# A four-layer graph network: destination buckets by size, and two node layers moved into the edge stages

## Chip, cores and metric

One NeuronCore of a Trainium2 chip runs the whole program. The metric is the device time of one execution in microseconds. Engines: PE (TensorE), DVE (VectorE), ACT (ScalarE), POOL (GpSimd), SP (SyncE); "L679" is line 679 of the kernel before.

## What is computed

6250 nodes with 128 features, 106,250 edges sorted by destination. Four layers follow each other, each with `x = layernorm(x + layer(x))`: an attention layer, an edge MLP, a continuous filter and a gated layer. The two that the change touches, cut to what matters:

```python
# layer 1, edge MLP
h = relu(concat(x[src], x[dst], edge_attr_32) @ W1.T + b1)
agg = segment_sum(h @ W2.T + b2, dst)
y = x + relu(agg @ Wu.T + bu)
x = layernorm(x + (layernorm(y) * gamma + beta))
# layer 2, filter
h1 = x @ lin1.T
W = ssp(edge_attr_50 @ w0.T + b0) @ w2.T + b2          # ssp(v) = softplus(v) - log 2
agg = segment_sum(c[:, None] * W * h1[src], dst)       # c: a cosine cutoff of edge_weight
x = layernorm(x + (ssp((h1 + agg) @ lin2.T + lin2_b) @ lin.T + lin_b))
```

## The kernel before

**Tiles and buckets.** 128 consecutive nodes are a bucket; there are NB = 49, and one more (NT = 50) takes what is padding. The edges of a bucket are cut into tiles of 128. There are 880 tiles (TILES), four to a batch (U = 4), 220 batches (BATCHES). Which bucket a tile adds to is data (`c.bucket_d`), made on the chip by `stage_lists` and loaded into registers; in this kernel the tiles of bucket 0 come first, then those of bucket 1, and so on. `acc`, `x` and other node arrays lie whole in SBUF as [128, 50, 128].

**An edge stage** (`stage_edges`, layer 1 or 2) is one block in which each engine runs its own queue in order, a step per batch, and semaphores tie them. POOL issues one indirect DMA per tile, that gathers the 128 source rows from a table in DRAM into `ring` (four batches deep, L679 in `gather_rows`); the slot of batch k is free when DVE has made the message of batch k - 4 (`freed`). SP loads edge attributes and, in layer 1, local row numbers, and writes a filler into `rows_by_src`. PE multiplies (`hidden`), DVE adds or multiplies the gathered rows to a message (L1332 in layer 1, L1337 in layer 2; layer 2 also has the softplus sum L1343 and four masks L1312 per batch), ACT applies relu or the parts of a softplus, PE sums the messages of a tile by a one-hot mask (`total`, L1231), DVE adds the result to its bucket in `acc` (L710). Later parts of a batch run at a lag of 1 to 4 steps. In layer 1 DVE also ranks the edges by source, 4 instructions for each of 49 buckets, spread over 196 steps.

**Node layers** run between the edge stages as stages of their own. A `sweep` takes the 50 buckets in turn: POOL copies (L499), PE transposes (L508), ACT copies (L530), PE multiplies (L520), DVE or ACT takes the product. `norm_stage` works on five pieces of ten buckets. After layer 1's edge stage come the sweep `l1out`, a norm with affine part and a second norm (with seven gathers of slots on POOL behind it); then layer 2 loads its weights (L1388) and runs the sweep `l2in`, which writes the table for the next gathers. After layer 2's edge stage come a sum of 6400 columns, the sweep `l2mid`, a softplus in pieces, the sweep `l2out` and a norm; then the gated layer loads its weights and its first stage starts. Each stage ends before the next begins.

Of the kernel before, what the change touches and what calls it, by code (L numbers as in the profile page):

```python
# [25 lines left out]
SP_ENGINE = mybir.EngineType.SP  # L26

P = 128
# [50 lines left out]
RANKS0 = B1_0 + NT * F  # L79
SPOTS0 = B1_0 + NT * F  # L80
# [80 lines left out]
def stage_setup(nc, c, t):  # L161

    with ExitStack() as ctx:
# [25 lines left out]
        def _(sp):  # L189
# [5 lines left out]
            sp.wait_ge(cleared, 1)  # L195
# [26 lines left out]
        def _(dve):  # L222
            dve.memset(c.x[:, N // P:NT, :], 0.0).then_inc(cleared, 1)
            dve.wait_ge(ints, 2)
# [7 lines left out]
def stage_lists(nc, c, t):  # L232
# [4 lines left out]
    with ExitStack() as ctx:  # L237
# [10 lines left out]
        slot0 = sb("li_slot0", [NB, NB], F32)  # L248
        own = sb("li_own", [P, NB], F32)
# [18 lines left out]
            "dends", "dstarts", "dfirst", "cols", "dbucket", "sends", "sstarts", "sfirst", "sbucket", "base",  # L268
# [3 lines left out]
        def _(dve):  # L272
# [9 lines left out]
            def tiles_of(side):  # L282
# [10 lines left out]
                done(dve.tensor_scalar(s[:, 3:4], s[:, 3:4], 1.0, None, ALU.max), side + "tiles")  # L293
                dve.wait_ge(m, M[side + "first"])
# [22 lines left out]
            for k in range(JC):  # L317
                q = min(P, TILES - k * P)
                done(dve.tensor_scalar(bucket_c[0:q, k:k + 1], psc[0:q, k:k + 1], -float(P), None, ALU.mult))
            for h in range(2):  # L320
# [3 lines left out]
                done(dve.tensor_copy(bucket_f[:, at], psb[:, h, 0:half]))  # L324
            done(dve.tensor_scalar(c.edge0, mask[32:33, :], float(E - 1), None, ALU.min))
            done(dve.tensor_copy(c.bucket_d, bucket_f[0:1, :]), "dused")

# [79 lines left out]
        def _(pe):  # L407
# [7 lines left out]
            for side in "ds":  # L415
                s = small[side]
                if side == "s":
                    pe.wait_ge(v, V["dused"])
# [4 lines left out]
                mark(pe.matmul(ps[0:NB, 2:3], c.before[0:NB, 0:NB], s[0:NB, 3:4], start=True, stop=True), side + "first")  # L423
# [8 lines left out]
                pe.wait_ge(v, V[side + "past"])  # L432
                for h in range(2):
                    ins = pe.matmul(psb[:, h, 0:half], c.ones[0:NB, :], past[0:NB, h * half:(h + 1) * half], start=True, stop=True)
                if side == "d":
                    for k in range(JC):
                        q = min(P, TILES - k * P)
                        ins = pe.matmul(psc[0:q, k:k + 1], past[0:NB, k * P:k * P + q], c.ones[0:NB, 0:1], start=True, stop=True)
# [247 lines left out]
def loaded_values(nc, row, k, engine, top):  # L686
# [3 lines left out]
        skip_runtime_bounds_check_because="the vector engine made them within these bounds")[1]  # L690

# [405 lines left out]
def stage_edges(nc, c, name, table, acc, buckets, local, layer):  # L1097
# [5 lines left out]
    with ExitStack() as ctx:  # L1103
# [15 lines left out]
        if layer == 1:  # L1119
# [5 lines left out]
            sources, ranked, slotted = sem("sources"), sem("ranked"), sem("slotted")  # L1125
        if layer == 2:
            by_tile = arena(c, SPOTS0, [JC, P])
            slot, high7, high9, wrong, row = (arena(c, B2_0 + n * TILES, [TILES]) for n in range(5))
            whole, shifted = (arena(c, B2_0 + n * TILES, [TILES], I32) for n in range(5, 7))
            pslot, spotted, numbered = pb("pslot", [P, 2, 512]), sem("spotted"), sem("numbered")  # L1130
            pt = pb("pt", [P, 2, U, P])
# [12 lines left out]
        @block.gpsimd  # L1144
        def _(pool):
            gather_rows(pool, c, table, ring, arrived, [(freed, 1)])

        @block.sync
        def _(sp):
            def step(k, i, r):  # L1150
                e0 = loaded_values(nc, c.edge0, k, SP_ENGINE, E - 1)

# [7 lines left out]
                if layer == 1:  # L1160
                    if is_first(k):
                        sp.wait_ge(start, 3)
# [11 lines left out]
        def _(act):  # L1174
# [19 lines left out]
            if layer == 2:  # L1194
                act.preload_act_table_set("natural_log_exp_and_others")
# [749 lines left out]
```

## Time and profile before

| | us |
|---|---|
| median of 3 runs | 6846.93 |
| lowest and highest | 6846.22, 6861.16 |
| the profiled execution | 6854.0 |
| its span, first to last instruction | 6852.3 |

The span and the busy times are of the profiled execution. Busy times of engines overlap. A matmul's end is modelled. "Idle before" is the time in which an engine did nothing ahead of an instruction, and the name behind it is what ended it; "issue" is time in which the profile shows nothing that it waited for.

### The profile page before, as it was taken

What the parts mean: (1) busy time and instruction counts of PE and PEld (TensorE: products, weight loads), DVE (VectorE), ACT (ScalarE), POOL (GpSimd) and SP (SyncE); (2) the same over time, 40 slices, a digit from 0 to 9 for tenths busy, and PEclk for the clock granted to TensorE, in tenths of its full rate; (3) what the DMA queues carried; (4) which work ended last, traced back from release to release, by engine and by line L of the source; (5) the groups of instructions that cost most, each with busy time, mean ns of one, the idle gap of its engine ahead of it and who ended that gap; (6) DMA issues with size and microseconds to landing.
All of it is one profiled execution on the core that took longest, in us unless ns stands there. A gap on an engine that the chain in (4) does not pass through costs nothing. (4 is left out here: it accounts for less than half of the span.)

```text
span 6852.3 us, 86541 instructions
## 1 busy us (share of the span) xinstructions
PE 4094.1 (60%) x20096; PEld 3327.7 (49%) x20096; DVE 3814.7 (56%) x10334; ACT 2050.5 (30%) x4691; POOL 4696.1 (69%) x5009
## 2 busy tenths in 40 slices
PE   4467666626666666368888886334334355555556
PEld 4466555525555555345555555333333255555544
DVE  7777777775666666665555555110111165555555
ACT  2588888722111111144444444111111000000003
POOL 1677777625777777567777774677777777777741
PEclk7677888758888888767777776555555577777768
DMA  3344444504444444322222222322222233333330
GB/s 92 109 131 130 135 130 130 112 19 121 132 131 134 133 135 137 43 65 69 69 69 70 69 69 19 93 77 76 76 77 76 61 104 102 101 103 103 103 50 19
DMA packets 469091, 629.73 MB, mean 92 GB/s; under 512 B 117872, under 2 KB 324329, under 8 KB 468597
## 3 DMA queue, kind: packets, MB, share of 16 engines
q0 software_dynamic: 155776, 345.75, 19.4%
q1 hardware_dynamic: 312822, 278.45, 15.0%
q8 instruction: 182, 2.98, 0.2%
q14 instruction: 311, 2.55, 0.1%
HBM read 485.92 MB, written 141.12 MB: 92 GB/s over the span
## 5 line engine op out<-in xcount | busy, mean ns | idle before, releaser
L679 POOL DMA_INDIRECT e_ring<-table,gather_i x1760 | 1843.6, 1047 | 553.3 <-issue 544.5
L1611 POOL DMA_INDIRECT rows_by_src<-rs_out,key x880 | 865.9, 984 | 325.4 <-issue 263.2
L679 POOL DMA_INDIRECT at_ring<-keys_values,gather_i x880 | 864.3, 982 | 302.1 <-issue 234.3
L679 POOL DMA_INDIRECT bw_ring_f<-table,gather_i x880 | 875.0, 994 | 274.2 <-issue 267.0
L1586 PE MATMUL rs_ph<-nodes,rs_hot_t 128*128 x1760 | 451.3, 438 | 710.8 <-ACT rs_out L1598 659.1
L1586 PEld LDWEIGHTS rs_ph<-nodes,rs_hot_t 128*128 128x128 f32 x1760 | 388.8, 325 | 773.2 <-issue 773.2
L1231 PE MATMUL e_pa<-e_msg,e_hot 128*128 128x128 f32 x3520 | 608.7, 328 | 175.2 <-DVE e_msg L1337 166.0
L1575 DVE TENSOR_SCALAR rs_hot_t<-rs_rows,part 128x512 f32<-128x512 bf16 x220 | 114.7, 522 | 990.7 <-PE rs_ph L1586 975.5
L1231 PEld LDWEIGHTS e_pa<-e_msg,e_hot 128*128 128x128 f32 x3520 | 556.2, 240 | 208.0 <-DVE e_msg L1337 198.8
L1656 PE MATMUL bw_paf<-bw_ring_f,bw_hot_f 128*128 128x128 f32 x1760 | 358.4, 368 | 488.5 <-issue 393.8
L1656 PEld LDWEIGHTS bw_paf<-bw_ring_f,bw_hot_f 128*128 128x128 f32 x1760 | 309.1, 264 | 532.0 <-issue 426.8
L1212 PE MATMUL e_ph<-l_w1e_by_tile,e_attr 128*128 128x512 f32 x440 | 302.4, 775 | 425.5 <-DVE e_tmp L1332 413.8
L710 DVE TENSOR_TENSOR arena<-arena,e_pa 128x128 f32 x1760 | 494.6, 281 | 76.3 <-PE e_pa L1231 34.2
L841 PE MATMUL at_pa<-at_msg,at_hot 128*128 128x145 f32 x1760 | 379.4, 375 | 240.4 <-DVE at_msg L1041 236.9
L710 DVE TENSOR_TENSOR arena<-arena,bw_paf 128x128 f32 x880 | 252.2, 287 | 445.4 <-PE bw_paf L1656 442.8
L1192 ACT ACTIVATE e_msg<-e_tmp 128x512 f32<-128x512 f32 x220 | 138.6, 630 | 1084.0 <-DVE e_tmp L1332 1080.0
L841 PEld LDWEIGHTS at_pa<-at_msg,at_hot 128*128 128x128 f32 x1760 | 319.3, 252 | 290.6 <-DVE at_msg L1041 288.9
L1824 ACT ACTIVATE ga_xt<-ga_pt 128x384 f32<-128x384 f32 x50 | 24.6, 492 | 1305.1 <-PE ga_pt L1806 1305.1
L1337 DVE TENSOR_TENSOR e_msg<-e_ph,e_ring 128x512 f32<-128x512 f32 x220 | 152.2, 692 | 444.9 <-issue 202.2
L1332 DVE TENSOR_TENSOR e_tmp<-e_ph,e_ring 128x512 f32<-128x512 f32 x220 | 151.9, 691 | 396.3 <-issue 307.7
L1214 PEld LDWEIGHTS e_ph<-arena,e_hot_t 128*128 128x128 f32 x1760 | 300.3, 242 | 143.7 <-issue 143.7
L1654 PE MATMUL bw_par<-bw_ring_r,bw_hot_r 128*128 128x129 f32 x1760 | 337.2, 355 | 48.7 <-DVE bw_hot_r L1673 46.7
(407 smaller groups left out, 9407.7 us busy)
## 6 DMA issues: line engine op xcount, KB each, us to landing
rows_by_src<-e_filler SPq DMA_DIRECT2D x220, 260.0 KB
bw_ring_r<-rows_by_src SPq DMA_DIRECT2D x220, 260.0 KB
at_rows<-local_rows SPq DMA_DIRECT2D x220, 128.0 KB, 3.5
e_ring<-table,gather_i POOLq DMA_INDIRECT x1760
e_rows<-local_rows SPq DMA_DIRECT2D x220, 128.0 KB
rs_rows<-local_rows SPq DMA_DIRECT2D x220, 128.0 KB, 3.2
e_attr<-edge_attr SPq DMA_DIRECT2D x880, 25.0 KB
at_ring<-keys_values,gather_i POOLq DMA_INDIRECT x880
```

The lines of the kernel that those rows point to most:

```text
L679: pool.indirect_dma_start(ring[:, r, u, :], None, table, bass.IndirectOffsetOnAxis(index, 0)).then_inc(arrived[r], 16)
L710: self.dve.tensor_tensor(to, to, self.psum[:, u, 0:self.width], ALU.add).then_inc(self.added, 1)
L841: ins = pe.matmul(pa[:, u, 0:C_END], hot[:, q, u, :], msg[:, q, u, :], start=True, stop=True)
L1212: pe.matmul(ph[:, q, :, :].rearrange("p u f -> p (u f)"), attr[:, r, :], c.w["w1e_by_tile"][:, :], start=True, stop=False)
L1214: ins = pe.matmul(ph[:, q, u, :], hot_t[:, r, u, :], c.by_dst[:, bass.ds(which[u], 1), :].rearrange("p one f -> p (one f)"), start=False, ...
L1231: ins = pe.matmul(pa[:, q, u, :], hot[:, r, u, :], msg[:, q, u, :], start=True, stop=True)
L1332: dve.tensor_tensor(tmp[:, q, :, :], ph[:, q, :, :], ring[:, r, :, :], ALU.add).then_inc(first, 1)
L1337: dve.tensor_tensor(msg[:, q, :, :], ph[:, q, :, :], ring[:, r, :, :], ALU.mult).then_inc(sent, 1)
L1586: ins = pe.matmul(ph[:, q, u, :], hot_t[:, r, u, :], c.x[:, bass.ds(which[u], 1), :].rearrange("p one f -> p (one f)"), start=True, stop=True)
L1611: pool.indirect_dma_start(table, bass.IndirectOffsetOnAxis(place, 0), out[:, r, u, :], None, bounds_check=SLOTS - 1, oob_is_err=False).the ...
L1654: ins = pe.matmul(to[:, 0:F + 1], lhs, ring[1][:, r, u, 0:F + 1], start=True, stop=True)
L1656: ins = pe.matmul(to[:, 0:F], lhs, ring[0][:, r, u, :], start=True, stop=True)
```

## The change

1. `stage_lists` puts the buckets in ascending order of their number of tiles (ties by number): a comparison of every bucket with every other gives each its place; `c.order` keeps the bucket at each place. Since small buckets come first, the first n + 1 of them never need more than (n + 1) x 880 / 49 tiles, so the batch in which the n-th is complete at the latest is a constant (`BUCKET_ENDS`), one per 4 or 5 batches.
2. `stage_edges` runs the node layers of a bucket behind its last batch, in the same queues, at lags of 4 to 17 steps. The number of the bucket is loaded from `c.order` into a register. The inverse root of a norm is now `exp(-0.5 ln(var + eps))` on ACT, with moments from bn_stats and bn_aggr on DVE. Layer 1 also computes `h1 = x @ lin1` for the filter and stores it, through `keep`, to a DRAM table of its own (`filter_rows`).
3. The sweeps `l1out`, `l2in`, `l2mid`, `l2out`, the norms `norm1`, `norm2`, the sum and the softplus stage are gone. The filter's weights are loaded ahead of the edge MLP layer. The seven gathers of slots come behind POOL's last gather in layer 1, and the slots are written at batch 204 and not at the end.

```diff
+BUCKET_ENDS = [(-(-(n + 1) * TILES // NB) - 1) // U for n in range(NB)]
+BUCKET_AT = {k: n for n, k in enumerate(BUCKET_ENDS)}
...
+def bucket_in_turn(nc, c, n, engine):
+    return nc.values_load_multi_w_load_instructions(
+        c.order[:, n:n + 1], engines=(engine,), min_val=0, max_val=NB - 1, ...)[1][0]
...
 # stage_lists, vector and tensor
+                    done(dve.tensor_scalar(slot0[:, :], c.ident[0:NB, 0:NB], s[:, 3:4], None, ALU.mult), "dtiles_on")
+                    done(dve.tensor_scalar(less[:, :], ps[0:NB, 128:128 + NB], s[:, 3:4], None, ALU.is_gt))
+                    done(dve.scalar_tensor_tensor(out=tied[:, :], in0=ps[0:NB, 128:128 + NB], scalar=s[:, 3:4], in1=c.before[0:NB, 0:NB],
+                                                  op0=ALU.is_equal, op1=ALU.mult))
+                    done(dve.tensor_tensor(less[:, :], less[:, :], tied[:, :], ALU.add), "dless")
...
+            done(dve.tensor_copy(s[:, 7:8], ps[0:NB, 3:4]))
+            done(dve.tensor_scalar(places[:, :], c.j[0:NB, 0:NB], s[:, 7:8], None, ALU.is_equal))
+            done(dve.tensor_scalar(s[:, 7:8], c.part[0:NB, :], -float(NB), None, ALU.add))
+            done(dve.tensor_scalar(name49[:, :], c.ones[0:NB, :], s[:, 7:8], None, ALU.mult), "names")
...
+            done(dve.tensor_copy(c.order, psc[96:97, 64:64 + NB]), "ordered")
...
 # stage_edges, sync
+                at = bucket_in_turn(nc, c, n, SP_ENGINE)
+                sp.wait_ge(kept, n + 1)
+                sp.dma_start(next_rows[bass.ds(at, 1), :, :]..., keep[:, n % 3, :]).then_inc(row_sent[n % 3], 16)
...
+                if layer == 1 and k >= 17:
+                    send_row(k - 17)
...
 # scalar: copy_sums, copy_nodes, copy_soft and keep_rows are copies out of PSUM
+            def inverse_root(n, had, of, to, count):
+                act.wait_ge(had, n + 1)
+                act.activation(to[:, 0:1], of[:, 1:2], ACT.Ln, bias=c.eps[:, 0:1]).then_inc(rooted, 1)
+                act.wait_ge(rooted, count + 1)
+                act.activation(to[:, 1:2], to[:, 0:1], ACT.Exp, scale=-0.5).then_inc(rooted, 1)
...
+            staggered(act, BATCHES, R, {
+                1: [(2, relu), (6, copy_sums), (8, first_root), (9, second_root), (12, copy_nodes), (14, keep_rows)],
+                2: [(6, copy_sums), (13, copy_soft), (1, softplus), (8, soften_nodes), (15, last_root)]}[layer])
...
 # tensor: turn_* are transpositions, update, mix, end a bias and a product, project a product
+            nodes = {1: [(5, turn_sums), (7, update), (11, turn_nodes), (13, project)],
+                     2: [(5, turn_sums), (7, mix), (12, turn_soft), (14, end)]}[layer]
...
 # vector
+            def update_nodes(n):
+                at = bucket_in_turn(nc, c, n, DVE_ENGINE)
+                dve.tensor_tensor(plus[:, :], of_bucket(c.x, at), c.w["beta"][:, :], ALU.add)
+                dve.wait_ge(updated, n + 1)
+                dve.scalar_tensor_tensor(out=mid[:, :], in0=c.w["b_both"][:, :], scalar=c.count[:, bass.ds(at, 1)], in1=pn[:, 1, 0:F], ...)
+                dve.scalar_tensor_tensor(out=y[:, :], in0=mid[:, :], scalar=0.0, in1=of_bucket(c.x, at), op0=ALU.max, op1=ALU.add)
+                dve.bn_stats(stat[:, 0, :], y[:, :])
+                dve.bn_aggr(mean[:, 0, :], stat[:, 0, :]).then_inc(moments, 1)
+            def scale_nodes(n):
+                dve.wait_ge(rooted, 4 * n + 2)
+                dve.scalar_tensor_tensor(out=t[:, :], in0=y[:, :], scalar=mean[:, 0, 0:1], in1=c.w["gamma"][:, :], ...)
+                dve.scalar_tensor_tensor(out=z[:, :], in0=t[:, :], scalar=root[:, 0, 1:2], in1=plus[:, :], ...)
+                dve.bn_stats(stat[:, 1, :], z[:, :])
+                dve.bn_aggr(mean[:, 1, :], stat[:, 1, :]).then_inc(moments2, 1)
+            def renew_nodes(n):
+                dve.wait_ge(rooted, 4 * n + 4 if layer == 1 else 2 * n + 2)
+                if layer == 1:
+                    dve.tensor_scalar(x_new[:, :], of[:, :], mv[:, 0:1], rs[:, 1:2], ALU.subtract, ALU.mult).then_inc(renewed, 1)
+                dve.tensor_scalar(of_bucket(c.x, at), of[:, :], mv[:, 0:1], rs[:, 1:2], ALU.subtract, ALU.mult).then_inc(renewed, 1)
+            def hold_rows(n):
+                dve.tensor_copy(of_bucket(h1, at), keep[:, n % 3, :]).then_inc(held, 1)
+            def join_sums(n):
+                if layer == 1:
+                    dve.tensor_copy(sums[:, :], of_bucket(acc, at)).then_inc(joined, 1)
+                if layer == 2:
+                    dve.tensor_tensor(sums[:, :], of_bucket(acc, at), of_bucket(h1, at), ALU.add).then_inc(joined, 1)
+            def round_off(n):
+                dve.scalar_tensor_tensor(out=node_soft[:, :], in0=node_pos[:, :], scalar=-LOG2, in1=node_t[:, :], ...)
+            def end_nodes(n):
+                dve.tensor_tensor(y[:, :], pn[:, 1, P:P + F], of_bucket(c.x, at), ALU.add)
+                dve.bn_stats(stat[:, :], y[:, :])
+                dve.bn_aggr(mean[:, :], stat[:, :]).then_inc(moments, 1)
+            node_steps = {1: [(4, join_sums), (8, update_nodes), (9, scale_nodes), (10, renew_nodes), (15, hold_rows)],
+                          2: [(4, join_sums), (9, round_off), (15, end_nodes), (16, renew_nodes)]}[layer]
...
+            for k in range(BATCHES, BATCHES + 17):
                 step(k, k // R, k % R)
...
-        sweep(nc, c, "l1out", ...)
-        norm_stage(nc, c, "norm1", y, mid, small, ..., behind=lambda pool: gather_spots(pool, c))
...
-        sweep(nc, c, "l2in", ...)
         stage_edges(nc, c, "e2_", ...)
-        vector_scalar_stage(nc, c, "l2sum", ...)
-        sweep(nc, c, "l2mid", ...)
-        piece_stage(nc, c, "l2soft", ...)
-        sweep(nc, c, "l2out", ...)
-        norm_stage(nc, c, "norm2", z, h1, small)
```

## Rows read from the trace of the kernel before

**Rows 1.** The page, part 1: busy time, share of the span, instructions.

```profile
PE 4094.1 (60%) x20096; PEld 3327.7 (49%) x20096; DVE 3814.7 (56%) x10334; ACT 2050.5 (30%) x4691; POOL 4696.1 (69%) x5009
```

**Rows 2.** Stretches: busy PE, PEld, DVE, ACT, POOL; PE's clock, DMA share, GB/s.

```profile
1601.00:2825.00 1224.00, 788.99 (x3960) 617.15 (x3960) 787.25 (x1742) 138.65 (x220) 930.69 (x880) 0.83 0.51 132
...
2825.00:2985.00 160.00, 50.95 (x355) 44.31 (x356) 118.50 (x180) 50.74 (x171) 75.65 (x118) 0.66 0.09 26
...
2985.00:4181.00 1196.00, 1020.72 (x4184) 700.71 (x4182) 709.39 (x2217) 551.39 (x881) 912.52 (x880) 0.73 0.28 68
...
4181.00:4293.00 112.00, 50.89 (x400) 48.19 (x400) 76.20 (x146) 53.81 (x126) 28.66 (x100) 0.71 0.00 1
...
3000.00:3012.00 12.00, 12.00 (x65) 8.94 (x64) 8.83 (x29) 7.74 (x13) 9.26 (x10) 0.84 0.31 87
```

**Rows 3.** POOL's groups, inside the MLP stage and the filter stage: busy, mean ns.

```profile
L679 POOL DMA_INDIRECT e_ring<-table,gather_i x655 | 700.4, 1069 | 199.7 <-issue 199.7
...
L679 POOL DMA_INDIRECT e_ring<-table,gather_i x524 | 540.5, 1031 | 159.8 <-issue 159.8
```

**Rows 4.** Order of time, from the last adds of the MLP stage to the filter: start, duration.

```profile
2822.93 1.58 DVE L710 TENSOR_TENSOR arena<-arena,e_pa 128x128 f32 x4 [0.46 <-PE e_pa L1231]
...
2938.34 7.04 DVE L639 TENSOR_TENSOR nodes<-arena,small 128x1280 f32<-128x1280 f32 x5
...
2946.47 0.36 SPq L1388 DMA_DIRECT2D l_mlp_w<-L_mlp_w  x1
...
2950.95 1.70 POOL L499 COPY l2in_fixed<-nodes 128x128 f32<-128x128 f32 x7 [19.66 <-POOLq L1382]
...
2984.63 0.97 POOL L679 DMA_INDIRECT e_ring<-table,gather_i  x1 [8.51 <-POOLq L478]
```

**Rows 5.** The same, from the last gather of the filter to the gated layer.

```profile
4164.52 0.94 POOL L679 DMA_INDIRECT e_ring<-table,gather_i  x1 [0.30 <-issue]
...
4179.37 1.57 DVE L710 TENSOR_TENSOR arena<-arena,e_pa 128x128 f32 x4 [0.79 <-PE e_pa L1231]
...
4290.57 1.49 DVE L639 TENSOR_TENSOR nodes<-arena,small 128x1280 f32<-128x1280 f32 x1
...
4293.23 0.37 SPq L1388 DMA_DIRECT2D l_w_in<-L_w_in  x1
```

**Rows 6.** The first bucket of the sweep l1out.

```profile
2825.36 0.95 PE L508 MATMUL l1out_pt<-ident,l1out_fixed 128*128 128x128 f32 x3 [2.58 <-POOL l1out_fixed L499]
...
2827.07 0.35 DVE L1505 SCALAR_TENSOR_TENSOR arena<-l_b_both,count,l1out_po 128x128 f32<-128x128 f32 x1 [2.56 <-PE l1out_po L520]
```

**Rows 7.** DVE at the start of the filter stage; two messages lie between these.

```profile
3003.38 0.69 DVE L1337 TENSOR_TENSOR e_msg<-e_ph,e_ring 128x512 f32<-128x512 f32 x1
...
3014.00 0.69 DVE L1337 TENSOR_TENSOR e_msg<-e_ph,e_ring 128x512 f32<-128x512 f32 x1
```

**Rows 8.** POOL and DVE in the middle of the filter stage.

```profile
3501.15 0.94 POOL L679 DMA_INDIRECT e_ring<-table,gather_i  x1 [0.30 <-issue]
...
3501.22 0.34 DVE L1312 TENSOR_SCALAR e_hot<-j,local_d,cutoff 128x128 f32<-128x128 f32 x1
...
3502.19 0.69 DVE L1343 SCALAR_TENSOR_TENSOR e_soft<-e_pos,e_tmp 128x512 f32<-128x512 f32 x1
...
3502.40 1.30 POOL L679 DMA_INDIRECT e_ring<-table,gather_i  x1 [0.30 <-issue]
...
3505.33 0.69 DVE L1337 TENSOR_TENSOR e_msg<-e_ph,e_ring 128x512 f32<-128x512 f32 x1 [2.25 <-issue]
```

**Rows 9.** POOL and DVE around two conversions of 880 columns.

```profile
3012.67 0.61 DVE L1278 CAST arena<-arena 128x880 int32<-128x880 f32 x1
...
3012.71 1.99 POOL L679 DMA_INDIRECT e_ring<-table,gather_i  x1 [0.30 <-issue]
...
3016.26 0.94 POOL L679 DMA_INDIRECT e_ring<-table,gather_i  x1 [0.30 <-issue]
...
3016.27 0.63 DVE L1280 TENSOR_SCALAR arena<-arena 128x880 int32<-128x880 int32 x1
```

More of the change, by code:

```diff
@@ L690, in loaded_values, with of_bucket @@
         skip_runtime_bounds_check_because="the vector engine made them within these bounds")[1]
+def bucket_in_turn(nc, c, n, engine):
+    return nc.values_load_multi_w_load_instructions(
+        c.order[:, n:n + 1], engines=(engine,), min_val=0, max_val=NB - 1,
+        skip_runtime_bounds_check_because="the vector engine made them within these bounds")[1][0]
+def of_bucket(whole, at, a=0, b=None):
+    return whole[:, bass.ds(at, 1), a:b if b else whole.shape[2]].rearrange("p one f -> p (one f)")
 class Adds:
@@ new lines, in inverse_root, with first_root @@
+            def inverse_root(n, had, of, to, count):
[3 more added lines that the diff above has]
+                act.activation(to[:, 1:2], to[:, 0:1], ACT.Exp, scale=-0.5).then_inc(rooted, 1)
+            def first_root(k, i, r):
+                n = BUCKET_AT.get(k)
+                if n is not None:
+                    inverse_root(n, moments, mean[:, 0, :], root[:, 0, :], 4 * n)
@@ new lines, in second_root, with copy_nodes @@
+            def second_root(k, i, r):
+                n = BUCKET_AT.get(k)
+                if n is not None:
+                    inverse_root(n, moments2, mean[:, 1, :], root[:, 1, :], 4 * n + 2)
+            def copy_nodes(k, i, r):
+                n = BUCKET_AT.get(k)
+                if n is None:
+                    return
+                act.wait_ge(turned_x, n + 1)
+                at_least(act, projected, n, None)
+                act.activation(x_t[:, :], pn[:, 2, 0:P], ACT.Copy).then_inc(copied_x, 1)
@@ new lines, in copy_soft, with last_root @@
+            def copy_soft(k, i, r):
+                n = BUCKET_AT.get(k)
+                if n is None:
+                    return
+                act.wait_ge(turned_s, n + 1)
+                at_least(act, ended, n, None)
+                act.activation(soft_t[:, :], pn[:, 0, P:2 * P], ACT.Copy).then_inc(copied_s, 1)
+            def last_root(k, i, r):
+                n = BUCKET_AT.get(k)
+                if n is not None:
+                    inverse_root(n, moments, mean, root, 2 * n)
+            act.preload_act_table_set("natural_log_exp_and_others")
@@ L1232, in total, with turn_sums @@
                 ins.then_inc(summed, 1)
+            def turn_sums(k, i, r):
+                n = BUCKET_AT.get(k)
+                if n is None:
+                    return
+                pe.wait_ge(joined, n + 1)
+                if layer == 2:
+                    pe.wait_ge(numbered, 2)
+                    at_least(pe, copied_s, n - 1, None)
+                at_least(pe, copied_t, n, None)
+                pe.transpose(pn[:, 0, 0:P], sums[:, :], c.ident[:, :]).then_inc(summed_t if layer == 1 else joined_t, 1)
@@ L1365, in step @@
                     number(k - R)
+                for lag, part in node_steps:
+                    if k - lag in BUCKET_AT:
+                        part(BUCKET_AT[k - lag])
             rounds(dve, BATCHES, R, step, peeled=2)
-            for k in range(BATCHES, BATCHES + add_lag):
+            for k in range(BATCHES, BATCHES + 17):
                 step(k, k // R, k % R)
@@ L1507, in edge_mlp_layer @@
-        norm_stage(nc, c, "norm1", y, mid, small,
-                   first=[("v", lambda e, at: e.scalar_tensor_tensor(out=y[:, at, :], in0=mid[:, at, :], scalar=0.0, in1=c.x[:, at, :], op0=ALU.max, op1=ALU.add))],
-                   affine=(c.w["gamma"][:, :], c.w["beta"][:, :]), plus=arena(c, ACC0, [NT, F]), behind=lambda pool: gather_spots(pool, c))
-def gather_spots(pool, c):
-    spotted = c.semaphore("l1_spotted")
-    by_tile, table = arena(c, SPOTS0, [JC, P]), c.slots.rearrange("(e one) -> e one", one=1)
-    for k in range(JC):
-        pool.indirect_dma_start(by_tile[:, k, :], None, table, bass.IndirectOffsetOnAxis(c.cols_i[:, k:k + 1], 0)).then_inc(spotted, 16)
-    pool.wait_ge(spotted, 16 * JC)
@@ L1898, in gnn_kernel @@
         c.clear_semaphores()
[L1899 to L1901 removed]
+        with ExitStack() as middle:
+            load_weights(nc, c, middle, t, "l2", natural=[(n, "L2_" + n) for n in ("mlp_w0", "mlp_b0", "mlp_w2", "lin1", "lin2", "lin")])
+            edge_mlp_layer(nc, c, t, small)
+            c.clear_semaphores()
+            filter_layer(nc, c)
         c.clear_semaphores()
```

246 lines of the change are left out of this document (192 added, 54 removed).

## The prediction

> **What bounds the kernel now.** I read the page first, then the busy time by stage, the groups of POOL in each edge stage, and the order of time at the borders of the stages. On the page POOL is the busiest engine with 69% [rows 1]; the stretches say where. In the edge stage of the MLP (1601 to 2825 us) and that of the filter (2985 to 4181) POOL is at 76% by its own busy time while DVE is at 64% and 59% [rows 2]. POOL's group shows what its rest is: 655 gathers of 1069 ns with 199.7 us idle, 0.305 us ahead of each, all of it "issue"; 524 of 1031 ns and the same 0.305 us in the filter [rows 3]. No semaphore holds it. A gather costs 1.37 us and 1.34 us, a stage has 880, and 880 times that is the stage: about 1200 and 1180 us. So both edge stages are as long as POOL needs to issue their gathers, and whatever the other engines do inside them is free while it doesn't reach POOL.
>
> Between the edge stages POOL issues no edge gather. After the last add of the MLP stage ends (2822.93 + 1.58 = 2824.5) the node layers run, and the first filter gather starts at 2984.6: 160.1 us. After the last add of the filter (4180.9) the node layers run until 4292.1 and the weights of the gated layer are asked for at 4293.2: 112.3 us [rows 4, 5]. In these two stretches DVE, PE and ACT are busy at 74%, 32%, 32% and at 68%, 45%, 48% [rows 2]: small layers one after the other. They are what the change can remove.
>
> **What goes.** The sweep after the MLP, its norm, the filter's input sweep, the sum, the two sweeps, the softplus and the norm of the filter. Of the first 160.1 us the loading of the filter's weights (2946.47 to 2950.95, 4.5 us) only moves ahead of the MLP layer, so 155.6 can go; of the second all 112.3 can.
>
> **What comes back as a tail.** The last bucket ends with the last batch, so its node chain runs behind the last add. One transposition, copy, product and evacuation took 1.7 us (2825.36 to 2827.07) and the DVE instruction behind it 0.35 [rows 6]. The MLP chain of one bucket is that hop (1.7 and the copy ahead, 0.3), five more DVE instructions to the moments (1.5), a root of two short ACT instructions (0.6), four DVE ones (1.3), a second root (0.6), the new rows (0.3), a second such hop (2.0) and a DMA to DRAM that has to land (3): 11 us. ACT takes its parts in order, and the last bucket's first copy is queued behind the second root of the bucket before, which is 4 us late itself: 15 us. The filter's chain is two hops, four short ACT instructions, two sets of DVE instructions and a root: 7 us, and 3 for the bucket ahead: 10 us. Clearing semaphores costs 1.1 us at each border (4292.06 to 4293.23), as now, and entry to the filter's first gather about 1. Gain of the first stretch 155.6 - 17 = 139, of the second 112.3 - 11 = 101, together 240 us.
>
> **What the moved work costs inside.** 49 buckets in 220 batches is one per 4.49 batches, 24.5 us in the MLP stage and 24.0 in the filter. DVE has 1.99 us per batch free in the MLP stage ((1224 - 787.25) / 220), 8.9 per bucket [rows 2]; I count 13 new instructions per bucket, eleven of up to 0.35 us, near 4.0, up to 1 for waits of one on another, and four loads of the bucket's number. It fits. bn_stats and bn_aggr are in no row: not under 0.07 and not over 0.35 us each by the nearest rows; I take 0.3 and 0.2. In the filter DVE gets 1.6 us of 9.9. PE looks the fullest there, 1020.7 of 1196 us [rows 2], so 0.8 us per batch or 3.6 per bucket free, against two hops' matmuls, 2.3 us. Another row shows what it can do: when the filter stage starts, DVE is late by its memset, and then the messages L1337 come at 3003.38 and 3014.00, three batches later, 3.54 us each [rows 7]. In that stretch PE is busy all 12.00 of 12 us, so 3.5 us is what PE needs for a batch where POOL offers one in 5.4, at a granted PE clock of 0.84 there against 0.73 over the stage, both means between the two levels, 0.5 (1.2 GHz) and 1.0 (2.4 GHz) [rows 2]. At 0.73 it would be 4.1, and with 0.5 us of node work per batch 4.6: still under 5.4.
>
> **The slack of the ring.** A wait of DVE reaches POOL only when the ring of four batches is empty. The last gather of a batch ended at 3503.70 and its message started at 3505.33 [rows 8]: POOL wants that slot back three batches (16.1 us) after the gather ended, the message ends 2.3 us after it, so 13.8 us are left. The new waits (ACT on the moments, PE on the joined sums, SP on the kept row) sit in the lag steps of the same queues. Behind the waiting ACT instruction are relu and softplus; behind SP's wait the attributes of a batch that PE needs four batches later. The worst that I can count is one batch, 5.4 us, under 13.8. I cost them at nothing; if the cover were gone it would be up to 5 us per bucket, 250 us a stage. SP's 50 more stores of 64 KB are one each 24 us against a DMA share of 0.51 [rows 2]: nothing.
>
> **DVE against POOL.** This is what I expect to be given back. Undisturbed gathers take 0.94 us; one takes 1.30 while DVE runs the softplus sum L1343, two SBUF inputs of 512 columns [rows 8], and the mean excess in the filter is (1031 - 940) x 4 = 0.36 us per batch, which has one such instruction. Beside a CAST of 880 columns, 0.61 us, a gather took 1.99 us, 1.05 too many; beside the integer shift of 0.63 us right after it none was lost [rows 9]. The masks L1312 of 128 columns, 0.34 us each, lie on gathers that took 0.94 [rows 8]. New per bucket: in the MLP stage four instructions with two SBUF inputs, two copies and two scalings within SBUF; in the filter two with two inputs and one scaling. By columns: 0.36 x 128/512 = 0.09 for a two-input one, 1.05 x 128/880 = 0.15 for a copy, 0 for a scaling as L1312: 0.66 and 0.18 us per bucket, 32 + 9 = 41 us. By duration: 0.36/0.69 x 0.35 = 0.18, 1.05/0.61 x 0.25 = 0.43, and 0.15 for a scaling: 1.9 and 0.5, 93 + 25 = 118 us. The least is nothing, if all are as harmless as L1312. I take 50, near the columns, because the nearest rows in size are those of L1312.
>
> The Trainium skill (SBUF — State Buffer, "SBUF: two separate sides") says that VectorE in a 2-port perf mode or with two SBUF inputs and GpSimd hold their common port pair exclusively for a whole instruction, and that this starves the descriptors of a gather. The CAST and L1343 agree with it; the shift doesn't show it. Read so, with whole instructions, it is rival C below and the sum would be near 6740; by the columns it is 6661.
>
> **Lists.** The order of the buckets costs some nine tiny DVE instructions and three PE ones in a stage where each waits for the one before: 3 to 6 us, I take 4. More padding or other gathers it doesn't make: the same 880 tiles.
>
> **The sum.** 240 - 50 - 4 = 186 us. The profiled execution took 6854.0 us (span 6852.3); less 186 is 6668. It is 7.1 above the median 6846.93, so for the median 6661.
>
> **Rivals.** (A) As above, POOL stays the bound and gives back some 50 us: 6661; chance 0.55. (B) Short DVE instructions don't disturb POOL at all: 240 - 4 = 236 us, 6611; 0.17. L1312 speaks for it, the CAST against. (C) Each new instruction that reads or writes only SBUF holds a gather for its whole duration: 4 x 0.35 + 2 x 0.25 + 2 x 0.34 = 2.6 us per bucket in the MLP stage and 2 x 0.35 + 0.34 = 1.0 in the filter, of which 0.94/1.25, three quarters, meet a gather: 132 us instead of 50, 6743; with the 118 us by duration 6729; 0.2. (D) Slower: the in-order waits of DVE, ACT and PE couple, so that each bucket's node chain stands in the edge pipeline. To lose 240 us over 98 buckets POOL must stand 2.5 us per bucket after the slack is used, for which the node steps must hold DVE for 8.9 + 2.5 = 11.4 us per bucket, about twice my count of 5 to 7. From there it decides; with waits of one batch per bucket, 5 us, the time would be 6661 + 98 x 5 = 7150, and less where part is hidden. The 3.54 us speak against it; 0.05. (E) Part of that: POOL stands now and then, and the gain shrinks to 20 to 60 us, 6790 to 6827; 0.03.
>
> **Range.** From (B) with shorter tails, 6600, to the upper end of the by-duration price, 6745: it leaves out D, E and what of C lies above. The likeliest case alone is 6635 to 6695. A change within 0.3% (21 us) is what a measurement of this kernel can't tell from none. Faster by more 0.94, within 0.01, slower 0.05.
>
> **What would show it.** Right: the first filter gather comes 15 to 20 us after the last add of the MLP stage, the gated weights 9 to 13 after the filter's; POOL's idle before a gather is 0.305 us with only "issue"; its mean gather grows from 1069 to about 1115 and from 1031 to about 1042 ns (each 10 ns is 8.8 us per stage). If they stay it is B, if they grow by 110 ns in the MLP stage and 40 in the filter it is C. Wrong altogether if POOL waits for DVE's L1332 or L1337, or if the tails are over 30 us. PE's clock may rise in the filter stage; it pays nothing while POOL is the bound.

## The result and the profile after

The changed kernel takes 6575.55 us, median of 8 runs (6573.24 to 6581.26), against 6847.02 for the kernel before in the same session: ratio 0.9601, 95% interval 0.959 to 0.9611, 271.5 us less. The forecast was 6661 with 6600 to 6745, a gain of 186. So the direction was right and the size wrong: the time lies below the low end. Its profiled execution has a span of 6585.0 us, 267.3 less than before, and this is where they went:

| piece (profiled spans) | before | after | difference | forecast |
|---|---|---|---|---|
| first gather of the MLP stage starts at | 1601.6 | 1607.6 | +6.0 | +8.5 (lists 4, weights 4.5) |
| start to start of its gathers, ns, x880 | 1362.6 | 1362.8 | +0.2 | +40 |
| its last gather's end to the filter's first gather | 184.3 | 43.4 | -140.9 | -143.1 |
| start to start of the filter's gathers, ns, x880 | 1342.3 | 1301.0 | -36.3 | +10 |
| the filter's last gather's end to the gated weights | 127.8 | 30.0 | -97.8 | -101 |
| all behind it | | | +1.5 | 0 |

Both borders and the start came out within 4 us each. What missed are the two terms inside the stages.

Line numbers from here on are those of the kernel whose trace is shown, so L679 before is L711 after. The page after, part 1 (busy time, share of the span, instructions; [rows 1] before):

```profile
PE 4000.9 (61%) x20087; PEld 3261.6 (50%) x20087; DVE 3868.3 (59%) x10949; ACT 2096.3 (32%) x5131; POOL 4565.4 (69%) x4799
```

POOL is still the busiest. Its gathers, grouped in the MLP stage and in the filter stage (busy us, mean ns, idle before and what ended it; [rows 3] before):

```profile
L711 POOL DMA_INDIRECT e_ring<-table,gather_i x880 | 930.9, 1058 | 276.8 <-issue 267.0 <-POOLq L1772 8.9 <-DVE e_tmp L1550 0.9
...
L711 POOL DMA_INDIRECT e_ring<-filter_rows,gather_i x880 | 876.5, 996 | 302.1 <-issue 267.6 <-POOLq L137 34.2 <-DVE e_msg L1555 0.3
```

[rows 3] are stretches inside the stages; over all 880 gathers the means before are 1058 and 1037 ns. 267 us of "issue" are 0.30 us ahead of each, as before; the rest of the idle time is the border ahead of the first gather. The 0.9 us that the line puts down to L1550 are three of these usual gaps of 0.30 us. So POOL stays the bound and never waits for the ring: the node steps cost it no wait, and 168 us more DVE work in the MLP stage (955.72 us busy here, 1250 us long, against 787.25 in 1224 in [rows 2]) left its gathers where they were:

```profile
1600.00:2850.00 1250.00, 831.70 (x4338) 651.10 (x4337) 955.72 (x2387) 216.44 (x575) 938.07 (x888) 0.85 0.52 133
...
2849.00:4013.00 1164.00, 988.34 (x4564) 699.35 (x4564) 785.14 (x2496) 624.04 (x1260) 876.54 (x880) 0.79 0.29 70
```

(Stretches: length, busy PE, PEld, DVE, ACT, POOL, granted clock, DMA share, GB/s.) The granted clock rose from 0.73 to 0.79 in the filter stage, between the levels 1.2 and 2.4 GHz; while POOL is the bound that pays nothing.

The two tails, in order of time ([rows 4, 5] before). The last add of the MLP stage ends at 2833.5, and after the node chains of the last two buckets the filter's weights stage is entered; the filter's last add ends at 4012.9 and the gated weights are asked for at 4024.4:

```profile
2831.92 1.58 DVE L753 TENSOR_TENSOR arena<-arena,e_pa 128x128 f32 x4 [0.32 <-DVE arena L753]
...
2849.93 0.94 POOL L711 DMA_INDIRECT e_ring<-filter_rows,gather_i  x1 [34.19 <-POOLq L137]
```

```profile
4011.30 1.57 DVE L753 TENSOR_TENSOR arena<-arena,e_pa 128x128 f32 x4 [0.46 <-issue]
...
4024.44 0.37 SPq L1673 DMA_DIRECT2D l_w_in<-L_w_in  x1
```

The filter's first gather starts at 2849.93, 16.4 us behind the add where 17 were forecast; the second tail is 11.6 where 11 were. bn_stats takes 0.29 us and bn_aggr 0.18, as assumed (0.3, 0.2).

**Why the filter's gathers became shorter.** POOL and DVE in the middle of the filter stage after (start, duration; [rows 8] before):

```profile
3401.43 1.29 POOL L711 DMA_INDIRECT e_ring<-filter_rows,gather_i  x1 [0.30 <-issue]
...
3406.77 0.94 POOL L711 DMA_INDIRECT e_ring<-filter_rows,gather_i  x1 [0.30 <-issue]
```

```profile
3401.22 0.69 DVE L1561 SCALAR_TENSOR_TENSOR e_soft<-e_pos,e_tmp 128x512 f32<-128x512 f32 x1
...
3406.81 0.29 DVE L1608 TENSOR_TENSOR e_sums<-arena 128x128 f32 x1
3407.02 0.28 DVE L1613 SCALAR_TENSOR_TENSOR e_node_soft<-e_node_pos,e_node_t 128x128 f32<-128x128 f32 x1
3407.22 0.68 DVE L1561 SCALAR_TENSOR_TENSOR e_soft<-e_pos,e_tmp 128x512 f32<-128x512 f32 x1
```

The softplus sum L1561 (L1343 before) starts 0.21 us ahead of a gather in the first of these batches, and that gather takes 0.35 us more. In the second batch two node steps stand in front of it, it starts 0.45 us behind the gather's start, and the gather takes its 0.94.

All gathers, sorted by what DVE runs at their start, show the same in both traces. A gather that starts while DVE runs the softplus sum, the one-hot mask or the ranking's product or addition (each with two SBUF inputs) ends 0.818 us behind the end of that instruction (of the starts with more than 0.13 us left, 193 of 193 under L1343 and 96 of 99 under the mask before), with a spread of 0.002 to 0.004 us. Alone it takes 0.944, so it loses what is left of the instruction at its start, less 0.13 us. The ranking's scan, also with two SBUF inputs, holds its gathers to 0.752 us behind its end, and some instructions with one SBUF input hold too, though not every time, such as the turned mask L1542 (bf16 in, 512 columns) and the conversions. The messages L1332 and L1337, as long as the sum but with one input in PSUM, hold nothing, at none of 99 gather starts of the trace before that had more than 0.13 us of them left.

In the filter before, 207 gathers ended 0.818 us behind L1343, and they carry 80.5 of the 82.2 us of excess over 0.944; for 194 of them the sum was running at their start (68.5 us), and in 187 of these it was the fourth gather of a batch. After, 89 gathers ended so behind L1561, with 42.6 of 45.8 us; for 74 the sum was running.

The law isn't complete for the short node instructions in the filter. Of 21 gathers that started with more than 0.13 us left of L1608 (two SBUF inputs, 128 columns), 16 lost nothing.

In the MLP stage the excess is 100.0 us before and 100.2 after. All 128-column node instructions that were running at a gather's start add up to under 1 us there. The rest is a balance of what they moved: under the scan 51.5 to 48.6 us, under the turned mask 8.6 to 2.2, under the one-hot mask 23.5 to 25.8, under the ranking's addition 5.2 to 9.7. That it comes out at nothing is chance, as far as the traces show.

### The profile page after: what moved, and what is told of

It is laid out like the page before. It is cut to its first block and busy times, and to the rows that moved or that the text cites. A ratio compares the mean times of both kernels' runs of the same rounds, so it can differ in the third digit from the quotient of the medians.

```text
span 6585.0 us, 88567 instructions
## 1 busy us (share of the span) xinstructions
PE 4000.9 (61%) x20087; PEld 3261.6 (50%) x20087; DVE 3868.3 (59%) x10949; ACT 2096.3 (32%) x5131; POOL 4565.4 (69%) x4799
## 5 line engine op out<-in xcount | busy, mean ns | idle before, releaser
L711 POOL DMA_INDIRECT e_ring<-table,gather_i x880 | 930.9, 1058 | 276.8 <-issue 267.0
L711 POOL DMA_INDIRECT e_ring<-filter_rows,gather_i x880 | 876.5, 996 | 302.1 <-issue 267.6
L711 POOL DMA_INDIRECT at_ring<-keys_values,gather_i x880 | 865.6, 984 | 302.1 <-issue 237.6
L711 POOL DMA_INDIRECT bw_ring_f<-table,gather_i x880 | 875.7, 995 | 274.2 <-issue 267.3
L1382 PE MATMUL e_pa<-e_msg,e_hot 128*128 128x128 f32 x3520 | 585.0, 320 | 130.5 <-DVE e_msg L1555 129.4
L1382 PEld LDWEIGHTS e_pa<-e_msg,e_hot 128*128 128x128 f32 x3520 | 536.5, 233 | 156.6 <-DVE e_msg L1555 154.4
L1363 PE MATMUL e_ph<-l_w1e_by_tile,e_attr 128*128 128x512 f32 x440 | 288.0, 741 | 375.9 <-DVE e_tmp L1550 351.3
L884 PE MATMUL at_pa<-at_msg,at_hot 128*128 128x145 f32 x1760 | 365.8, 365 | 226.4 <-DVE at_msg L1084 225.7
L884 PEld LDWEIGHTS at_pa<-at_msg,at_hot 128*128 128x128 f32 x1760 | 305.6, 243 | 278.1 <-DVE at_msg L1084 275.9
L841 PE MATMUL at_pq<-arena,at_hot_t 128*128 x1760 | 336.5, 353 | 44.6 <-ACT at_hot_t L915 33.6
```

Of the source, the lines that this page charges most:

```text
L711: pool.indirect_dma_start(ring[:, r, u, :], None, table, bass.IndirectOffsetOnAxis(index, 0)).then_inc(arrived[r], 16)
L841: ins = pe.matmul(pq[:, q, u, 0:QW], hot_t[:, q, u, :], c.query[:, bass.ds(which[u], 1), :].rearrange("p one f -> p (one f)"), start=True, ...
L884: ins = pe.matmul(pa[:, u, 0:C_END], hot[:, q, u, :], msg[:, q, u, :], start=True, stop=True)
L1363: pe.matmul(ph[:, q, :, :].rearrange("p u f -> p (u f)"), attr[:, r, :], c.w["w1e_by_tile"][:, :], start=True, stop=False)
L1382: ins = pe.matmul(pa[:, q, u, :], hot[:, r, u, :], msg[:, q, u, :], start=True, stop=True)
```

## Experiments

**Theory 1:** a gather loses what is left, at its start, of a VectorE instruction that holds an SBUF port which, by this theory, VectorE shares with GpSimd; few new instructions lie on a start, and in the filter the node steps push the softplus sum off it. **Theory 2,** a rival for the filter's gain: the new order of the buckets itself. **Theory 3** came up with run 2. A further rival is the prediction's own price, by columns or by duration.

Each ratio is against the kernel before on the same chip (6857 to 6874 us there), from interleaved runs; the changed kernel has 0.9601, from the session of the result. "Excess" is the time of a stage's 880 gathers over 0.944 us each.

**1. order_only: the order of the buckets alone** (`stage_lists` of the changed kernel in the kernel before). 

> The kernel before with the new order of the buckets alone; all node layers stay stages of their own. Theory 1 (a DVE instruction holds a gather only if it is running when the gather starts, and in the kernel before the softplus sum L1343 stands at 194 of 220 such starts; the node instructions of the change move it away): the order changes nothing there, the filter's gathers stay at a mean of 1039 ns, the MLP's at 1060, and the time is 1 to 5 us above the kernel before for the longer lists. Theory 2 (the new order of the edges makes the filter's gathers cheaper): the mean falls to about 996 ns and the time by some 35 us.

Measured: 6859.90 us, ratio 1.0001 (0.9992 to 1.0011); excess in the filter 87.8 us. The order gives nothing.

**2 to 4. before_d05, before_d12, before_psum: the port by itself, in the kernel before.** Delay the softplus sum by a memset of 512 or 1344 columns, or take one of its SBUF inputs away:

```diff
+                    def late_soften():
+                        at_least(dve, idled, k - 2, None)
+                        dve.memset(idle[:, :], 0.0).then_inc(idled, 1)   # [P, 512] or [P, 1344]
+                        soften(*behind(k, i, r, 2))
```

> The kernel before with a memset of 512 columns (about 0.43 us) in front of the softplus sum in the filter stage. Theory 1: the sum now starts some 0.2 us behind the gather's start and ends ahead of the next one; its hits fall from 194 to under 40, the excess of the filter's gathers over 944 ns falls from 82 to some 20 us, and the time by 55 to 70 us although DVE has more to do. Theory 2 or contention over the whole duration: the same or slower, since the sum is as long as before and DVE is busier.

> The same with 1344 columns (about 1.15 us). Theory 1: the sum now runs across the start of the next gather, so most of the excess is back: 60 to 85 us of it, and a time within 25 us of the kernel before. If only the room or the spacing on DVE mattered, it would be as the short delay or better.

Both missed. With 512 columns 6928.58 us, ratio 1.0099 (1.0082 to 1.0116), excess 162.6 us, so 68 us slower where 55 to 70 less were expected; with 1344 columns 7095.89, ratio 1.0355 (1.0338 to 1.0373), excess 334, so 243 us slower where at most 25 were. Two lines of DVE from the first, and POOL's gather of the same moment, show why:

```profile
3408.35 0.48 DVE L1356 MEMSET e_idle<- 128x512 f32 x1
...
3408.76 0.62 DVE L1344 SCALAR_TENSOR_TENSOR e_soft<-e_pos,e_tmp 128x512 f32<-128x512 f32 x1
...
3408.45 1.74 POOL L679 DMA_INDIRECT e_ring<-table,gather_i  x1 [0.30 <-issue]
```

The gather starts during the memset, 0.31 us ahead of the sum, and yet ends at 3410.19, 0.81 behind the sum's end. All 123 gathers that started during the memset did so, 0.83 us lost each, and 58 more that started just ahead of it. With the long memset 157 gathers that started just ahead of it, 1.25 us before the sum on average, waited for the sum too, 1.7 us lost each. A memset alone holds nothing (four gathers under one of 6400 columns, 5.4 us, took 0.94 each). So here the hold begins before the sum does: the theory is that it begins when the sum is queued, that is handed to DVE while the memset still runs. That is theory 3. The trace doesn't record when an instruction is queued.

Run 4 takes one SBUF input away:

```diff
-            pos = sb("pos", [P, 2, U, P])
+            pos = pt        # in PSUM, and two waits that order its reuse
```

> The kernel before with one of the two inputs of the softplus sum in PSUM: ACT writes the relu part back in place, and PE waits for the sum before it reuses the bank. Place and length of the sum stay. Theory 1, with the port that two SBUF inputs take as its cause: no hits at all although the sum stands at the same starts, excess from 82 to some 15 us, time 60 to 75 us less. If what counts is any DVE instruction at that place, the excess stays.

Measured: 6777.23 us, ratio 0.9881 (0.9865 to 0.9898), 80 us less, excess 6.1 us. With one SBUF input the same sum at the same place costs its gathers nothing: 174 gathers started while it ran, and each took its 0.94. A rival by which any DVE instruction there delays the gather falls.

**5. before_w05: the delay without the queue.** As run 2, with `at_least(dve, idled, k - 1, None)` between memset and sum. 

> The kernel before, with the same 512-column memset ahead of the softplus sum as in the run before_d05, but VectorE now waits for the memset's end before the sum is dispatched. Theory 3 (a sum with two SBUF inputs takes the port from GpSimd as soon as it is queued behind the running instruction, keeps it to its own end, and a gather that starts in that time waits for that end): the sum now comes some 0.5 us later and is never queued behind the memset, so it starts about 0.35 us after the fourth gather's start and ends before the next one's. The gather excess over 0.944 us in the filter stage falls from 82 us to 10 to 30, the time by 50 to 70 us: about 6785 to 6805 beside a kernel before of 6857. Rival (where the sum stands in the gather decides, queued or not, because the gather can be caught for its first half microsecond): as in before_d05, excess 160 us, time about 6930.

Measured: 6788.92 us, ratio 0.9875 (0.9858 to 0.9892), 86 us less; excess 9.8 us. One wait turns a loss of 68 us into a gain of 86. In order of time:

```profile
3406.98 0.48 DVE L1356 MEMSET e_idle<- 128x512 f32 x1
3407.50 0.69 DVE L1344 SCALAR_TENSOR_TENSOR e_soft<-e_pos,e_tmp 128x512 f32<-128x512 f32 x1
...
3407.00 0.94 POOL L679 DMA_INDIRECT e_ring<-table,gather_i  x1 [0.31 <-issue]
```

The gather of 3407.00 starts during the memset again and loses nothing, and so do all 84 that did. The rival falls, by 22 of the gathers of this run: they start 0.10 to 0.45 us ahead of the sum and lose nothing, where in run 2 all 156 that started there waited for the sum. The gain is somewhat more than the 72 us of excess that went, about the width of the interval.

Theory 3 is no general law, though. In the changed kernel 52 gathers started while L1594 or L1608 ran with the softplus sum directly behind, and none of them waited for the sum; nine started under L1613 with the sum directly behind, and all nine did. What sets these apart stays open.

**6. nodes_behind: the node steps behind the sum.** In the changed kernel:

```diff
+                    def soften_then_nodes():
+                        soften(*behind(k, i, r, 2))
+                        for lag, part in node_steps:      # of the step before
+                            if k - 1 - lag in BUCKET_AT:
+                                part(BUCKET_AT[k - 1 - lag])
```

> The changed kernel with the filter's node steps of a batch issued directly behind the softplus sum instead of ahead of it; the same instructions and the same adds. If the filter's gain of 36 us inside the stage comes from the node steps pushing the softplus sum behind the start of a gather, it goes away: excess over 0.944 us in the filter from 46 us back to 75 to 90, mean gather from 1301 to about 1340 ns, time about 6605 to 6620 beside 6576 for the changed kernel. Rival (the gain comes from something else, such as the order of the buckets or the changed clock): it stays at 6576, within 5 us.

Measured: 6648.12 us, ratio 0.9671 (0.9654 to 0.9689), 0.0070 or 48 us above the changed kernel, where 30 to 45 were expected; excess in the filter 104.5 us, 58.7 more than in the changed kernel and more than in the kernel before, and in the MLP stage, which the edit leaves alone, 10.5 less. One batch in order of time:

```profile
3402.96 0.69 DVE L1561 SCALAR_TENSOR_TENSOR e_soft<-e_pos,e_tmp 128x512 f32<-128x512 f32 x1
3403.57 0.28 DVE L1608 TENSOR_TENSOR e_sums<-arena 128x128 f32 x1
...
3403.11 1.56 POOL L711 DMA_INDIRECT e_ring<-filter_rows,gather_i  x1 [0.30 <-issue]
```

The filter's gain does come from the place of the node steps. The extra: L1608 has two SBUF inputs and is queued directly behind the sum, and this gather ends 0.82 us behind the end of L1608 (3403.85), not of the sum (3403.65). Of 42 gathers held by a sum with L1608 directly behind it, 40 ended over 1.0 us behind the sum's end (mean of all 1.10); the 41 with L1619 behind it (one input from PSUM) and the 43 with L1594 (one SBUF input) all ended some 0.817 behind it.

**7, 8. after_psum, best: the sum in PSUM in the changed kernel, then the one-hot masks too.** Run 7 is the edit of run 4. Run 8 also builds the MLP's mask by four instructions of 128 columns with one SBUF input.

> The changed kernel with the relu part of the softplus sum kept in PSUM, so that the sum has one SBUF input, as in before_psum. Port theory: the filter's excess falls from 46 us to 6 to 12, the time to 6576 - 37 = about 6540 (6532 to 6548). If the 36 us that the change gained inside the filter had another cause than the port, the 80 us of before_psum come on top: about 6496.

Measured: 6546.68 us, ratio 0.9527 (0.9509 to 0.9544), 0.0074 below the changed kernel; excess in the filter 8.8 us, and 92.6 in the MLP stage. The trace's 45 us agree with the 51 us of the ratio.

```diff
-    dve.tensor_tensor(hot[:, r, :, :], over(c.j[:, 0:P], U), wide(local[...], P), ALU.is_equal)
+    dve.tensor_scalar(hot[:, r, u, :], c.j[:, 0:P], local[...], None, ALU.is_equal)   # four, u = 0 to 3
```

> The run after_psum, and in the MLP stage the one-hot masks built per tile with one SBUF input and a per-partition scalar (four instructions of 128 columns) instead of one instruction of 512 columns with two SBUF inputs. Port theory: of the MLP's excess of 100 us the 25.8 that start under that mask go, perhaps partly turned into hits by the copy scan behind it: 15 to 25 us, time about 6515 to 6525. Rival (a gather is caught by any VectorE instruction that follows, whatever its inputs): no gain over after_psum, 6540, or a loss from the longer queue of VectorE.

Measured: 6559.07 us, ratio 0.9540 (0.9523 to 0.9558): no gain over run 7. The mask's share did fall, from 23.0 to 3.1 us, but four instructions keep DVE busy for 1.08 us a batch where one took 0.69, all behind them came later, and the ranking's instructions gained what it lost: the scan 46.6 to 55.0 us, its two neighbours 18.4 to 36.2, the match 0.3 to 4.7. A shorter hold saved, and others moved onto gather starts.

**9, 10. adds_apart, adds_together: more node-like additions in the MLP stage.** Eight more per bucket, 392 in all, two SBUF inputs of 128 columns:

```diff
+    dve.tensor_tensor(more[:, i, :], c.w["gamma"][:, :], c.w["beta"][:, :], ALU.add)
```

> The changed kernel with eight more additions of 128 columns (two SBUF inputs, SBUF output) per bucket in the MLP stage, 392 in all, one in each of eight different batches and each ahead of an add with a PSUM input. By the law found (a gather loses only the rest of the instruction that holds the port at its start, less 0.13 us) one of 0.28 us at a random phase of the 1.25 us cycle costs (0.28 - 0.13)^2 / 2 / 1.25 = 0.009 us: 3 to 8 us in all, time about 6580. By the price by columns of the prediction 0.09 us each: 35 us, 6611. By duration 0.18 us each: 70 us, 6645.

Measured: 6621.27 us, ratio 0.9628 (0.9612 to 0.9644), 0.0027 or 19 us above the changed kernel. By its trace the additions themselves lay on 14 starts and cost 0.9 us, below the law's figure; but the MLP's excess rose from 100.2 to 120.5, of it 9.2 under the mask (114 starts to 135), 5.5 under the ranking's product and addition and 4.5 under the turned mask. The direct price is under a tenth of the price by columns and no more than the law says. The expectation missed the total: that the additions move other instructions onto gather starts was not foreseen, and it is the larger part.

> The same 392 additions, but the eight of a bucket directly behind one another in one batch. If only what is left of a single instruction counts, the same 3 to 8 us as adds_apart. If a queued instruction with two SBUF inputs takes the port over from the one before it (theory 3), the eight hold it as one of 1.8 to 2.0 us, like the scan of 1.94 us that costs 1.0 us each time: 45 to 60 us, time about 6620 to 6635.

Measured: 6604.65 us, ratio 0.9613 (0.9597 to 0.9629), 8 us above, the intervals overlapping; excess 109.1 us, 10.7 of it on the 53 starts within the eight. So eight narrow instructions in a row don't hold the port as one: the 14 gathers that started under the first five lost no more than the rest of that one. But of the 39 that started under the last three, 22 waited for the eighth or the copy L1600 behind it, some 0.46 us each, and most of the others lost nothing. The hand-over of run 6 happens at times, not all along. What decides it stays open.

**11. constants_psum: the constants of mask and scan in PSUM**, on top of run 7:

```diff
+    dve.tensor_copy(pn[:, 3, 256:384], c.j[:, 0:P]); dve.tensor_copy(pn[:, 3, 384:385], c.ones[:, 0:1])
-    over(c.j[:, 0:P], U)                        # in the mask
+    over(pn[:, 3, 256:384], U)
-    c.ones[:, 0:1].broadcast_to([P, CHUNK])     # in the scan
+    pn[:, 3, 384:385].broadcast_to([P, CHUNK])
```

(The node product moves to the bank of the transposed nodes, so that PE writes nothing into the constants' bank.)

> The run after_psum, and in the MLP stage the column numbers that the one-hot mask compares with and the constant one that the ranking scan multiplies with are read from PSUM instead of SBUF, so that both have one SBUF input; the instructions and their order stay. Port theory: the 25 us of the mask and the 47 us of the scan go from the MLP's excess, 93 us to 20 to 30, and the time from 6547 to about 6475 to 6490. If the scan holds the port whatever its inputs are, only the mask's part goes: about 6522. If the saving moves to the instructions behind, as in the run best, nothing is gained.

Measured: 6500.72 us, ratio 0.9457 (0.9441 to 0.9473), 0.0070 or 48 us below run 7 and 99 below the changed kernel: faster than both kernels of this case. Excess in the MLP stage 92.6 to 38.7 us, next to none of it under mask or scan. A scan and the gather that starts during it, here and then in the changed kernel:

```profile
2008.13 1.95 DVE L1486 TENSOR_TENSOR_SCAN arena<-e_pn,base,arena 128x832 f32<-128x832 f32 x1
...
2009.10 0.94 POOL L711 DMA_INDIRECT e_ring<-table,gather_i  x1 [0.30 <-issue]
```

```profile
2008.84 1.94 DVE L1479 TENSOR_TENSOR_SCAN arena<-ones,base,arena 128x832 f32<-128x832 f32 x1
...
2009.42 2.12 POOL L711 DMA_INDIRECT e_ring<-table,gather_i  x1 [0.30 <-issue]
```

The saving is 11 us short of the least expected: of the 70 us the mask and scan held, all went, and 14 came back, with the ranking's match, product and addition at 32.2 us where they had 18.7.

## Why the prediction was wrong

**Right.** That POOL's gathers are the length of both stages; that what can be won lies between the stages (139 and 101 us forecast net of the tails, 140.9 - 4.5 = 136.4 and 97.8 measured); the tails (17 and 11, measured 16.4 and 11.5); that the node steps' waits stay inside the slack of the ring: from the message's end to the slot's next gather the median is 13.2 and 13.5 us after, the least 4.9 and 7.4, and POOL's idle before a gather is 0.30 us of "issue" still. Rival D, coupled queues, had no sign of it. Padding and gathers stayed as they were. The lists and the moved weights cost 6 and not 8.5.

**Wrong: the term "DVE against POOL", +50 us.** It was +0.2 in the MLP stage where 40 were forecast and -36.3 in the filter where +10 were. That is 86 us, the whole miss of 85. One of its rows was misread: it charged 1.05 us to the CAST L1278 [rows 9], but directly behind the CAST stood the softplus sum:

```profile
3013.20 0.69 DVE L1343 SCALAR_TENSOR_TENSOR e_soft<-e_pos,e_tmp 128x512 f32<-128x512 f32 x1
```

The sum ends at 3013.89 and the gather at 3014.70, 0.81 behind it: the gather waited for the sum. In run 5, where the sum is kept away, the same CAST took 0.44 us from a gather that started 0.05 us into it. Nearly half of the price by columns in the MLP stage (0.30 of 0.66 us per bucket) rests on the 1.05. And the shift beside which "none was lost" starts at 3016.27, 0.01 us behind its gather, so it was harmless by its place and not by its kind: another such shift of 0.61 us, L1299 in run 5, ran at a gather's start and cost it 0.35 us.

The step from the rows to new instructions was wrong in three ways.
- It scaled a loss by columns or by duration. The loss is what is left of the instruction at a gather's start, less 0.13 us. For an instruction of d us at a random place in the 1.25 us between starts that is (d - 0.13)^2 / 2 / 1.25: 0.02 us for 0.35, against the 0.09 and the 0.18 of the two scalings. This is an estimate from the law, and no run measures it by itself; run 9 has less, 0.9 us for 392.
- It took 0.36 us per batch as what such an instruction costs. It was what this one costs at its place: queue and gathers ran in step, and it lay on a gather's start 194 times in 220 batches. At random it would cost 0.125.
- The lower bound was nothing, "if all are as harmless as L1312". But an instruction ahead of another one also moves it. In the filter that took the softplus sum off 120 gather starts (194 to 74). This gain, with no row for its size but [rows 8] for its cause (the sum starts at 3502.19, the gather at 3502.40), was in no rival. Run 6 shows it: the same instructions behind the sum cost 48 us more.

Rival B (6611, short instructions don't disturb POOL) came out in the MLP stage, where their direct cost was under 1 us, and would have been right but for the filter; that the instructions they moved cancelled out there was chance. Rival C, every new instruction a hold of its whole length, is excluded by the MLP's means, 1058 ns before and after, and by run 9. The Trainium skill (SBUF — State Buffer, "SBUF: two separate sides") calls the shared pair of ports "an exclusive lock, not a bandwidth split", which VectorE takes for a whole instruction in a 2-port perf mode or, against a GpSimd instruction that reads SBUF, with two SBUF inputs. Runs 4 and 11 agree: with one input moved to PSUM the filter's excess goes from 82 to 6 us. For starved descriptors, which the prediction put down to both kinds, the page names the 2-port modes. It tells of a `tensor_tensor` that did not stall a DMA issued by GpSimd; here the measurement decides otherwise, as the mask L1536, a tensor_tensor, held 106 gathers of the changed kernel for 25.8 us. The page also gives the pair to whichever instruction starts first; in run 2 the gather started 0.31 us ahead of the sum and waited for it all the same. And a lock is paid for only by the gather that arrives while it is held, and only for what is left of it; rival C charged the whole instruction to every gather that it overlaps.

## What to carry to other kernels

When GpSimd issues gathers back to back and is the bound, what VectorE's instructions cost it is decided by which of them hold a gather and where they lie against its start, not by how many there are: list each gather's excess by the VectorE instruction running at its start, and price a new instruction by what is left of it there. Move one input of the long two-input instructions that show up to PSUM; that took 99 us here without touching the order. And what moves such an instruction in time can gain or lose as much as the added work itself.

## What was not expected of the hardware

- With a two-input instruction directly behind a memset, the hold begins while the memset still runs: 123 gathers that started in the memset lost 0.83 us on average where the sum takes 0.69, and with a semaphore wait between the two, 84 such gathers lost nothing (runs 2 and 5).
- The hold can pass to the next queued two-input instruction: with L1608 behind the sum, gathers ended 1.10 us behind the sum's end on average instead of 0.818 (run 6); among eight additions of 0.28 us it did for 22 of 53 gathers, all of them started under the last three (run 10).
- A scan of 1.95 us with one input in PSUM costs its gathers nothing, and with both in SBUF 1.0 us each time (run 11).
